# Head sums as 32x32 tiles in another head order, with value and gate weights loaded in pieces

## What was changed

- The head sums become matmuls of 32x32 tiles, 16 for a batch of lags, two batches for a tile of tokens; the products of a tile lie in one buffer, packed by lag. They write four banks of PSUM, which the state work shares with them, and come out with the head within the block and the channel block exchanged.
- So values, gates and the output run in this other order of heads. The weights of values and gates are brought into it by their loads, four DMAs each, in pieces of 32 floats (128 bytes); the output weight by four DMAs of whole rows.
- Not the queries but the keys are moved between partitions, and the decay of a chunk is taken from `wpow` (`td_turned` is gone).
- `chunk_states` and `read_states` work on all four banks at once; the orders on all engines are written anew, with a few matmuls more that nothing reads (`warm_up`, `keep_busy`, `keep_going`, `keep_warm`).

```diff
+PAIRED = (L + 1) * P // 2
+BATCHES = ((0, 1), (2, 3, 4))
-        kd, prod = sb("kd", [P, 2, N]), sb("prod", [P, RING, N])
+        kd, prod = sb("kd", [P, 2, N]), sb("prod", [P, KT, PAIRED])
-        st = [psum(f"st{k}", N) for k in range(BANKS)]
-        hs = [psum(f"hs{k}", N) for k in range(2)]
+        four = ctx.enter_context(nc.psum_tensor("four", [P, H4, N], F32))
+        bank = [four[:, k, :] for k in range(H4)]
+        by_head = lambda ap, h: ap.rearrange("p (k h d) -> p k h d", h=H4, d=D)[:, :, h, :]
+        out_block = lambda n, h: flat(w_sb[n][:, :, :])[:, h * C:(h + 1) * C].rearrange("p (k d) -> p k d", d=D)
+            def load_turned(n, src):
+                for h in range(H4):
+                    sp.dma_start(out_block(n, h), by_head(src.rearrange("p k c -> p (k c)"), h)).then_inc(w_ld[n], 16)
-            def turn_queries(n):
-                sp.wait_ge(rw_ready, n + 1)
-                        sp.dma_start(rw_turned[of_head(c), h, :], rw[of_head(h), c, :]).then_inc(rw_ld, 16)
+            def turn_keys(n):
+                sp.wait_ge(kw_ready, n + 1)
+                after(sp, ktok_ready, n)
+                        sp.dma_start(kw_turned[of_head(c), h, :], kw[of_head(h), c, :]).then_inc(k_ld, 16)
-            for c in range(KT):
-                sp.dma_start(td_turned[of_head(c), :],
-                             params[:, 0, c].rearrange("(h d) -> d h", d=D),
-                             allow_slow_non_contiguous=True).then_inc(td_ld, 16)
-            load_w("v", wvT)
+            load_turned("v", wvT)
             load_x(2)
             load_x(3)
-            load_w("g", wgT)
+            load_turned("g", wgT)
             load_row(lnb_sb[:], lnb, lnb_ld)
-            load_w("o", woT)
+            for c in range(KT):
+                sp.dma_start(w_sb["o"][of_head(c), :, :], woT[:, c, :].rearrange("(h d) n -> d h n", d=D)).then_inc(w_ld["o"], 16)
-            def head_sums(n, j):
-                w = offsets(j)[-1][2]
-                pe.wait_ge(prod_ready, k + 1)
-                after(pe, mul_done, k - 1)
-                pe.matmul(hs[k % 2][:, 0:w], heads, prod[:, k % RING, 0:w], start=True, stop=True).then_inc(sum_done, 1)
+            def head_sums(n, b):
+                js = BATCHES[b]
+                w = slice(js[0] * P, min((js[-1] + 1) * P, PAIRED))
+                pe.wait_ge(prod_ready, ring(n, js[-1]) + 1)
+                if b == 0:
+                    pe.wait_ge(s_ready, H4 * (n + 1))
+                else:
+                    pe.wait_ge(oiT_ready, KT * (n + 1))
+                for h in range(H4):
+                    for c in range(KT):
+                        ins = pe.matmul(four[of_head(c), h, 0:w.stop - w.start], heads[of_head(h), of_head(h)],
+                                        prod[of_head(h), c, w], start=True, stop=True)
+                ins.then_inc(sum_done, 1)
-            def chunk_states(n, pair):
+            def chunk_states(n):
...
+                after(pe, mul_done, SLOTS * n)
-            def read_states(n, pair):
-                pe.wait_ge(rw_ld, 16 * KT * H4 * (n + 1))
+            def read_states(n):
+                pe.wait_ge(rw_ready, n + 1)
                 pe.wait_ge(s_ready, H4 * (n + 1))
+                pe.wait_ge(mul_done, ring(n, BATCHES[0][-1]) + 1)
...
```

More of the change, by code:

```diff
@@ L126, in decoder_layer @@
         rb_sb = sb("rb_sb", [P, NE])
[L127 to L132, removed]
+        nlam, wrev, wrev_carry = sb("nlam", [P, KT]), sb("wrev", [P, KT, L]), sb("wrev_carry", [P, KT, L])
+        wpow, w8_carry = sb("wpow", [P, KT, L + 1]), sb("w8_carry", [P, KT])
+        wscan = sb("wscan", [P, KT, D * NCH])
         rates = sb("rates", [P, 2, KT])
@@ L148, in decoder_layer @@
         vT = sb("vT", [P, KT, L + TILES * P])
-        kd, prod = sb("kd", [P, 2, N]), sb("prod", [P, RING, N])
+        kd, prod = sb("kd", [P, 2, N]), sb("prod", [P, KT, PAIRED])
         muls = sb("muls", [P, RING, N])
-        kw, rw = sb("kw", [P, KT, P]), sb("rw", [P, KT, P])
+        kw, rw, kw_turned = (sb(n, [P, KT, P]) for n in ("kw", "rw", "kw_turned"))
         ktok, vtok = sb("ktok", [P, N]), sb("vtok", [P, N])
-        rw_turned = sb("rw_turned", [P, H4, P])
         vexp = sb("vexp", [P, NG, Q, D])
-        states = [sb(f"states{k}", [P, H4, D, NCH]) for k in range(2)]
+        states = [sb(f"states{k}", [P, KT, D, NCH]) for k in range(2)]
         oiT = sb("oiT", [P, KT, GT * Q * D])
@@ L210, in decoder_layer @@
                              "ptab_full", "ptab_ready"))
-        nlam_ready, wpow_ready, w8_ready, wscan_ready, ew_ready, xdecay_ready, edge_zero = (sem(n) for n in (
-            "nlam_ready", "wpow_ready", "w8_ready", "wscan_ready", "ew_ready", "xdecay_ready", "edge_zero"))
+        nlam_ready, wpow_ready, wscan_ready, ew_ready, xdecay_ready, edge_zero = (sem(n) for n in (
+            "nlam_ready", "wpow_ready", "wscan_ready", "ew_ready", "xdecay_ready", "edge_zero"))
+        wrev_ready = sem("wrev_ready")
         bn_done = [sem(f"bn_done{k}") for k in range(4)]
@@ L461, in _ @@
             inverse_root(0, 3)
-            decayed_queries(0)
-            edges()
+            add_ln_bias(0)
+            decayed_keys(0)
             product(0, 0)
-            decayed_keys(0)
             product(0, 1)
-            decayed_keys(1)
             product(0, 2)
             product(0, 3)
+            product(0, 4)
+            decayed_queries(0)
+            add_ln_bias(1)
+            add_ln_bias(2)
+            add_ln_bias(3)
+            decayed_keys(1)
             shift_difference(2)
             shift_difference(3)
-            product(0, 4)
+            product(1, 0)
+            product(1, 1)
             decayed_queries(1)
[L474 to L477, removed]
             add(0, 1)
+            product(1, 2)
             add(0, 2)
@@ L481, in _ @@
             add(0, 4)
-            add_ln_bias(2)
-            product(1, 2)
             product(1, 3)
+            decayed_keys(2)
             product(1, 4)
             product(2, 0)
-            decayed_keys(2)
+            decayed_queries(2)
+            product(2, 1)
             add(1, 1)
-            product(2, 1)
-            add_ln_bias(3)
-            inverse_root(1, 0)
[L492 to L496, removed]
-            add(1, 4)
[L498 to L502, removed]
+            add(1, 2)
+            decayed_keys(3)
+            product(2, 2)
+            add(1, 3)
+            product(2, 3)
+            inverse_root(1, 0)
+            product(2, 4)
+            add(1, 4)
             product(3, 0)
             product(3, 1)
+            add(2, 1)
+            decayed_queries(3)
+            product(3, 2)
             inverse_root(1, 1)
+            add(2, 2)
+            product(3, 3)
+            add(2, 3)
+            product(3, 4)
+            inverse_root(2, 0)
             inverse_root(2, 1)
-            decayed_queries(3)
-            add(2, 3)
             add(2, 4)
-            product(3, 2)
+            later_terms(0)
             add(3, 1)
[L512 to L515, removed]
             later_terms(1)
             add(3, 2)
-            inverse_root(2, 2)
             add(3, 3)
             add(3, 4)
+            inverse_root(1, 2)
+            inverse_root(2, 2)
+            inverse_root(1, 3)
             later_terms(2)
-            inverse_root(1, 3)
             inverse_root(2, 3)
             own_term(2)
+            later_terms(3)
             numerator(2)
-            later_terms(3)
             own_term(3)
             numerator(3)
+            add_ffn_bias(2)
             inverse_root(3, 2)
             mean_shift(2)
-            add_ffn_bias(2)
             inverse_root(3, 3)
@@ L610, in evacuate @@
                 if s == MAIN:
-                    for ready, count in {"r": ((prod_ready, SLOTS), (rw_ready, 1)), "k": ((prod_ready, SLOTS), (kw_ready, 2)),
-                                         "v": (), "g": ((og_ready, 1),)}[n]:
+                    for ready, count in {"r": ((prod_ready, SLOTS), (rw_ready, 1)), "k": ((prod_ready, SLOTS), (kw_ready, 2)), "v": (),
+                                         "g": ((og_ready, 1),)}[n]:
                         act.wait_ge(ready, count)
-                src = pj[u][:, :].rearrange("p (c t w) -> p t c w", c=U, w=P)
+                by_token = pj[u][:, :].rearrange("p (c t) -> p c t", c=U)
+                by_place = pj[u][:, :].rearrange("p (c t w) -> p t c w", c=U, w=P)
+                mine = slice(U * u, U * (u + 1))
                 if n == "v":
[L617 to L623, removed]
-                else:
-                    act.copy(dst, src).then_inc(proj_ready[n], 1)
+                    ins = act.copy(vT[:, mine, L + s * T:L + (s + 1) * T], by_token)
+                elif n == "g":
+                    ins = fn(gT[:, at(TT * s):at(TT * s) + TT, mine, :], by_place, ACT.Tanh, scale=0.5)
+                else:
```

(232 more changed lines are left out.)

262 lines of the change are left out of this document (82 added, 180 removed).

## The computation

```python
r, k, v = xr @ Wr.T, xk @ Wk.T, xv @ Wv.T;  g = sigmoid(xg @ Wg.T)      # C = 512, H = 16 heads, D = 32
def step(S, inp):                                                        # over 512 tokens
    r_t, k_t, v_t = inp
    kv = k_t[..., :, None] * v_t[..., None, :]
    o = einsum('bhi,bhij->bhj', r_t, S + u[None, :, :, None] * kv)
    S = w[None, :, :, None] * S + kv
    return (S, o)
y = o * g @ Wo.T                                                         # then a layer norm and a residual
```

## Where the time went without the edit

| what | value |
|---|---|
| time, median of 3 | 169.74 us |
| profiled execution: its time, its span on the slowest core | 169.87 us, 167.8 us |
| PE busy | 151.7 us (90%) |
| DVE busy | 121.8 us (73%) |
| POOL busy | 83.9 us (50%) |
| ACT busy | 65.8 us (39%) |
| chain that ended last | PE 65%, DVE 22%, issue 6%, DMA 3% |
| value weight, gate weight: issue to landing | 13.4 us, 16.0 us |

### One profiled run, no edit

The page is one execution under the profiler, slowest core; times in us unless marked ns, Lnnn a source line. Parts: engine busy times, 40 slices in busy tenths (PEclk is TensorE's granted clock), DMA queues, the critical chain, the costliest instruction groups (busy, mean ns, idle before and its releaser), DMA issues.

```text
span 167.8 us, 4102 instructions; the slowest of 8 cores (162.7 to 167.8 us)
## 1 busy us (share of the span) xinstructions
PE 151.7 (90%) x1547; PEld 106.2 (63%) x1547; DVE 121.8 (73%) x239; ACT 65.8 (39%) x196; POOL 83.9 (50%) x111
## 2 busy tenths in 40 slices
PE   7829999999999999999999989999949998996962
PEld 7728888888657788745787447673524753555621
DVE  1760464232599250897998979999899999999894
ACT  3210583689838609464014948039100301220110
POOL 0300014536393988469981498537875204435710
PEclk9975899999996999999999999999996599999999
DMA  6798994210000000012500110001181000000003
GB/s 150 209 317 290 349 380 129 67 27 17 6 0 4 0 0 6 16 27 39 234 4 8 27 29 17 0 20 27 24 187 71 0 0 2 4 0 0 0 0 125
DMA packets 7187, 11.79 MB, mean 70 GB/s; under 512 B 2272, under 2 KB 4960, under 8 KB 6400
## 3 DMA queue, kind: packets, MB, share of 16 engines
q1 hardware_dynamic: 7168, 11.54, 22.6%
HBM read 9.96 MB, written 0.52 MB: 62 GB/s over the span
## 4 chain that ended last, share of the span: by engine, by line
PE 65%; DVE 22%; issue 6%; DMA 3%; DVEq 1%; SPq 1%; ACT 0%
PE pj L808 34%; PE hs L820 8%; PE bk L861 7%; PE st L834 4%; PE st L848 4%; DVE xnT L1275 4%; DMA par<-params 3%; DVE st_bn L1096 2%; DVE oiT L1195 2%; PE bk L879 2%; DVE states L1185 2%; DVE muls L1166 1%; DVE norm L1115 1%; PE bk L918 1%; PE bk L873 1%
## 5 line engine op out<-in xcount | busy, mean ns | idle before, releaser
L424 POOL TENSOR_TENSOR prod<-rT,kd 128x512 f32<-128x512 f32 (+6 forms) x28 | 20.9, 762 | 17.1 <-PE hs L820 8.6
L369 POOL TENSOR_TENSOR rstd<-var,mhalf 128x1 f32<-128x1 f32 x14 | 8.0, 574 | 37.1 <-DVE var L1105 37.0
L433 POOL TENSOR_TENSOR oT<-oT,muls 128x448 f32<-128x448 f32 (+6 forms) x28 | 20.7, 740 | 10.2 <-DVE muls L1166 7.9
L640 ACT ACTIVATE kd<-kT,wpow 128x16 f32<-128x16 f32 (+5 forms) x96 | 23.7, 333 | 2.3 <-POOL prod L424 2.3
L808 PE MATMUL pj<-mix_sb,w_r 128*128 128x256 f32 x64 | 19.1, 468 | 3.2 <-DVE mix_sb L1134 3.2
L1185 DVE TENSOR_TENSOR_SCAN states<-wscan,st 128x512 f32<-128x512 f32 x16 | 18.8, 1206 | 3.1 <-ACT wscan L566 2.9
L808 PEld LDWEIGHTS pj<-mix_sb,w_r 128*128 128x128 f32 x64 | 15.4, 242 | 6.5 <-DMA w_r<-wrT 3.5
L820 PE MATMUL hs<-prod,cc 128*128 128x512 f32 (+1 forms) x40 | 18.8, 572 | 0.1
L1134 DVE SCALAR_TENSOR_TENSOR mix_sb<-xx,par,xnT 128x256 f32<-128x256 f32 x32 | 14.9, 528 | 2.3 <-PE pj L808 2.2
L861 PE MATMUL bk<-w_o,oT 128*128 128x512 f32 x32 | 15.3, 622 | 0.3 <-issue 0.3
L808 PE MATMUL pj<-mix_sb,w_g 128*128 128x256 f32 x64 | 14.8, 382 | 0.0
(11 more groups left out here) (145 smaller groups left out, 241.7 us busy)
## 6 DMA issues: line engine op xcount, KB each, us to landing
x_sb<-x SPq DMA_DIRECT2D x4, 256.0 KB, 8.4
w_r<-wrT SPq DMA_DIRECT2D x1, 1024.0 KB, 8.9
w_k<-wkT SPq DMA_DIRECT2D x1, 1024.0 KB, 11.5
w_v<-wvT SPq DMA_DIRECT2D x1, 1024.0 KB, 13.4
w_g<-wgT SPq DMA_DIRECT2D x1, 1024.0 KB, 16.0
w_o<-woT SPq DMA_DIRECT2D x1, 1024.0 KB, 17.6
vctx<-ctxT SPq DMA_DIRECT2D x2, 512.0 KB, 11.8
rw_turned<-rw SPq DMA_DIRECT2D x64, 16.0 KB, 1.8
```

Of the source, the lines that this page charges most:

```text
L424: ins = tt(tile(prod[:, k % RING, a:z], L - d), chunks(rT[:, at(n)])[:, :, d:L], src, ALU.mult)
L433: tt(o[:, :, d:L], o[:, :, d:L], tile(muls[:, mul_ring(n, j) % RING, a:z], L - d), ALU.add).then_inc(added, 1)
L640: ins = fn(tile(kd[:, k % 2, a + c * w:a + c * w + w], L - d), tile(kT[:, at(n), c, :], L)[:, :, 0:L - d], ACT.Copy, scale=by)
```

## Measured

The changed kernel took 189.46 us (median of four runs, 187.73 to 191.17) against 170.31 us for the kernel before on the same chips, about 19 us more.
| what | before | after |
|---|---|---|
| time, median | 170.31 us | 189.46 us |
| profiled execution, its span on the slowest core | 169.87 us, 167.8 us | 187.73 us, 185.7 us |
| PE, DVE busy | 151.7, 121.8 us | 153.3, 122.8 us |
| first matmuls of the chunk states start | 42.4 us | 55.8 us |
| from there to the end of the span | 125.4 us | 129.9 us |

The account below looks back on a forecast made before the run. TensorE was taken to set the pace first and VectorE later. From 169.7 us, 11 us were taken off for cheaper head sums and 4 us added for slower loads, giving about 163 us, range 154 to 175.

Parts of the forecast that it names:

- The price of a piece: Value and gate weight loads: 20 ns per 128-byte piece on a DMA engine, 10 us for one weight, 7 us more.
- The prediction's way to a slower kernel: Weight loads at 41 ns a piece: gate weight lands near 61 us, time near 185 us; chance of slower 0.27.
- the landings hold the gate projection, and the second input tiles queued between, by 3 to 5 us: At the start, weights landing at 29 and 40 us delay these two by 3 to 5 us; 4 us in the sum.
- Moving keys instead of queries shifts a wait: Moves between partitions: moving keys rather than queries only shifts a wait and adds no work on PE.
- The head sums' own term: Head sums on PE: 18.8 us falls to 5.4 us as 128 tiled matmuls, so PE gains about 13.4 us.
- I count 11 of the 13.4 us as gain: Of PE's 13.4 us saved on head sums, 11 us shortens the kernel, as DVE had room from 42 to 80 us.

## Review

### Why the prediction was wrong

It forecast 163 us (154 to 175): 11 us gained by cheaper head sums, 3 to 5 us lost to the loads. The kernel took 189.46 us (188.2 us in the runs compared below, against 169.6 us for the kernel before), and the main cause is shown: with the value and gate weights loaded in whole rows again, in their old order of heads, it took 170.2 us. In this kernel the 128-byte pieces cost 18.0 us of the 18.6 us.

- **The price of a piece was nearly right.** The prediction took 20 ns a piece on a DMA engine; the kernel before with nothing changed but these loads gives 17.5 ns, by an estimate from the busy share of its DMA engines. The last quarter of the gate weight was issued at 29.7 us and took between 5.6 and 7.9 us to land, so it was there before 38 us; 40 us was forecast, and PE used it at 38.0 us. On two other cores PE did wait for it, for 1.7 and 2.1 us, so this part of the forecast wait exists and is small. The prediction's way to a slower kernel, 41 ns a piece and a gate weight at 61 us, gave nearly the measured time (185 us) for a reason that did not occur; that nearness is chance.
- **The step that failed is "the landings hold the gate projection, and the second input tiles queued between, by 3 to 5 us".** It looked at the two weights and at the tiles between them, and not at what is queued behind them, nor at where the new orders of POOL, ACT and DVE first need it. The first state matmuls came 13.4 us later than before. The bias row landed at 39.4 us, and POOL's first work on tile 0 stood behind its use; through POOL, ACT and the copy of the values that held PE for 8.3 us. The second input tiles, landing at 25.7 us, held DVE's decay rates, which the new order puts behind them, then ACT's tables and the copy of the keys, and PE for 3.1 us. With the bias added behind the first products instead, the keys were ready to be moved at 31.3 us, and DVE could turn them only at 52.6 us, as SyncE was issuing loads until 38.2 us.
- **The new order and the pieces cost together, not each alone.** The same pieces in the kernel before took it from 169.7 to 172.2 us, 2.5 us; the new order without the pieces took 170.2 us, 0.6 us more than the kernel before, which is within the noise. Together they cost 18.6 us. Mending one wait alone brought little, as the next stood beside it: with the bias added behind the first products 3.6 us, with the keys not moved about 5 us (one run).
- **"Moving keys instead of queries shifts a wait" was too light while pieces fill the queue**: leaving the moves out gave about 5 us there. With the weights in whole rows it gave 0.5 us, so there the sentence was right.
- **The head sums' own term came out near, in part by luck**: forecast 5.4 us, measured 6.6 us, a saving on PE of 12.2 us instead of 13.4 us. The working multiplied the code's 128 matmuls by 18.6 ns, which is the price of one record of the trace, and the trace shows two records for each matmul. With the 256 records, scaled by columns as the prediction did, it would have been 10.7 us. Measured were 26 ns for a record of 288 columns on average, 1.4 times the 18.6 ns of one of 128 columns and not 2.25 times, and the two errors nearly cancelled.
- **"I count 11 of the 13.4 us as gain" failed as well.** With whole rows and unmoved keys the kernel took 169.8 us, the same as before (169.6 us). In its trace the reads of the last state end at 116.2 us, against 127.6 us before, 11.4 us ahead; both kernels then end at 167.8 us. The stretches behind that point, before and then this run:

```profile
127.60:168.00 40.40, 33.29 (x130) 19.37 (x130) 35.77 (x65) 5.91 (x17) 14.49 (x17) 0.92 0.04 14
```
```profile
116.20:168.00 51.80, 40.78 (x192) 24.84 (x192) 44.34 (x82) 5.50 (x17) 22.64 (x25) 0.86 0.06 21
```

DVE has 44.3 us of work left behind the last state reads instead of 35.8 us, and PE 40.8 us instead of 33.3 us: the new order brings the states forward and leaves the output of tile 2 and the sums of the second WKV for later. The 11.4 us went into 8.6 us more of DVE work and 2.8 us more of DVE idle there. Of the 8.6 us, 6.3 us are work put off: between the first state matmuls and that point DVE is busy for 63.2 us instead of 69.5 us. The rest is DVE being busy for longer in all, 125.4 us over the span instead of 121.8 us. That is read from the traces, not tried. What was tried: with 26 unread matmuls taken out of the kernel of 169.8 us and 14 put behind the last transposes it took 2.7 us more, so nothing shows that they ate the gain, and what they are worth alone stays open; and doing its head sums three times, 13.2 us more of PE, cost 15.0 us, so time on PE counts within this order. What stays open is how much of the gain another order of DVE's work would bring home.

On the DMA, the trace bears on two statements of the Trainium skill. "DMA: Bandwidth & Descriptors", section "Why small descriptors are slow (HBM only)", names a fixed cost for each packet and its descriptors; the trace agrees in direction, as 17.5 ns for 128 bytes is 7.3 GB/s on an engine, while the large pieces ran at 315 GB/s over 16 engines that were busy for 0.96 of the time, 20.5 GB/s on each. The same page, section "Queues, rings and completion order", has each engine consume its descriptors in ring order; by that rule the bias row is served behind the pieces ahead of it, and the trace agrees: the row was issued at 32.0 us, right behind them, and landed at 39.4 us, while the last of them had landed by 37.6 us.

### What to carry to other kernels

When a load is made slower, follow the queue past it: list what is issued behind it, and for each find the first instruction in every engine's order that waits for it, as one small row can hold all that stands behind its use. Waits that end at about the same time hide each other, so mend them together or judge each with the others gone. A saving on one engine may not be earned when the other engine's work behind it doesn't move forward with it, as the traces here suggest; compare both engines' busy time behind a common milestone before counting it.

### What the runs showed of the hardware

- A DMA of 2,048 pieces of 128 bytes kept SyncE in its issue for 0.6 to 8.7 us (15.45 us for the four of the value weight, 9.15 us for those of the gate weight), against 0.4 and 1.4 us for these weights in one DMA each before. So the loads behind are not only served late, they are issued late (the bias row at 32.0 us instead of 11.5 us), and so is everything else on that sequencer, such as the keys' moves.
- 16 moves of 16 KB between partitions took SyncE about 0.6 us each, 10 to 13 us for a tile (the moves of tiles 2 and 3 in the changed kernel: 12.71 and 10.40 us).
- Where 7 matmuls that nothing reads were taken out, PE was idle for 1.84 us on the slowest core, the granted clock of that stretch of 10 us was 0.83 instead of 1.00, and eight matmul records behind the gap took 3.51 us instead of 1.99 us. The clock was lower there on four of the eight cores and stayed at 1.00 on the others. Later in the same two runs the clock fell in both, only in different stretches. The whole edit, with 26 such matmuls out and 14 moved, cost 2.7 us.
- 16 tiles of 32x32 do run side by side in this use too: 256 matmul records with 288 columns on average, 427 ns each in the middle, took 6.6 us in all, where one after another they would take over 100 us.
- An fp32 matmul of the code is two records of the trace: a call for 7 unread matmuls shows as x14, the 128 head sums as x256.
